# Joined last stage of a decoder kernel: bias through TensorE, norms per four tiles and in steps, scaled weights two tiles later

**Profile.** One profiled execution on the slowest core, in us unless ns is written; L12 is line 12 of the kernel. 1 busy time (PEld: TensorE's weight loads), 2 busy tenths in 40 slices (PEclk: granted clock), 3 DMA queues, 4 the chain that ended last, 5 costly groups with the idle time before them and its releaser, 6 DMA issues. The chain is left out here.

```text
span 2971.8 us, 63208 instructions
## 1 busy us (share of the span) xinstructions
PE 2467.0 (83%) x22704; PEld 1394.3 (47%) x22704; DVE 2471.4 (83%) x5602; ACT 2162.7 (73%) x2728; POOL 654.7 (22%) x1528
## 2 busy tenths in 40 slices
PE   5999997989999688888887878878888888876998
PEld 2333333344444245555555555555555555533665
DVE  5888887866666599999999999999999999956444
ACT  5777775113333389999999999999999999944432
POOL 0000000012222243332333333333333333220000
PEclk9999998799999779989999999899989899978999
DMA  6000000114434589999999999999999999941000
GB/s 188 2 2 1 2 2 2 50 59 115 116 101 120 110 143 175 177 173 179 168 172 184 184 174 176 172 184 174 168 170 183 168 170 181 194 130 39 15 15 22
DMA packets 1114569, 353.97 MB, mean 119 GB/s; under 512 B 1074890, under 2 KB 1088954, under 8 KB 1114324
## 3 DMA queue, kind: packets, MB, share of 16 engines
q1 hardware_dynamic: 1114324, 350.69, 62.2%
HBM read 75.03 MB, written 39.90 MB: 39 GB/s over the span
## 5 line engine op out<-in xcount | busy, mean ns | idle before, releaser
L1232 DVE TENSOR_SCALAR_CACHE_REDUCE p_sc<-p_ps_s 128x1000 f32<-128x1000 f32 x1344 | 1515.9, 1195 | 51.7 <-PE p_ps_s L1134 45.4
L1209 ACT ACTIVATE p_e<-p_sc,p_bias,q_scales 128x3072 uint16<-128x3072 f32 x448 | 1290.9, 2882 | 82.5 <-POOL p_bias L1086 78.1
L1134 PE MATMUL p_ps_s<-p_kT,p_qs 96*128 96x500 bf16 x2688 | 858.2, 403 | 303.6 <-DVE p_sc L1232 284.8
L1162 PEld LDWEIGHTS p_ps_o<-p_vh,p_et 128*128 128x128 f16 (+1 forms) x10528 | 473.0, 98 | 349.3 <-issue 61.7
L1162 PE MATMUL p_ps_o<-p_vh,p_et 128*128 128x32 f16 (+1 forms) x10528 | 477.1, 178 | 9.7 <-DMA p_et<-p_e 4.9
L1134 PEld LDWEIGHTS p_ps_s<-p_kT,p_qs 96*128 96x128 bf16 x2688 | 163.6, 100 | 433.9 <-DVE p_sc L1232 382.1
L1145 PE MATMUL p_ps_t<-identb,p_e 128*128 128x128 bf16 x3360 | 284.1, 231 | 3.0 <-ACT p_et L1193 3.0
L783 POOL TENSOR_TENSOR p_kd<-p_kd,p_part 125x512 f32<-125x512 f32 x48 | 55.5, 1156 | 902.8 <-ACT p_part L835 902.8
L489 PE MATMUL p_ps_u<-p_pair,p_w 128*64 128x448 f32 x896 | 216.9, 583 | 21.8 <-DVE p_pair L320 18.3
L320 DVE TENSOR_SCALAR p_pair<-p_hn,p_hb 128x112 f32<-128x112 f32 x1120 | 218.0, 270 | 4.7 <-issue 2.9
L835 ACT ACTIVATE p_part<-p_kd 125x512 bf16<-125x512 f32 x48 | 30.2, 630 | 255.5 <-DVE p_kd L896 255.5
(11 more groups left out here) (178 smaller groups left out, 2944.8 us busy)
## 6 DMA issues: line engine op xcount, KB each, us to landing
k_parts_T<-p_kTs SPq DMA_DIRECT2D x96, 187.5 KB, 5.7
p_kT<-k_parts_T SPq DMA_DIRECT2D x96, 187.5 KB, 3.2
p_ctxT<-in_ctxT SPq DMA_DIRECT2D x24, 500.0 KB, 4.1
v_rows<-p_vf SPq DMA_DIRECT2D x48, 250.0 KB
p_vf<-v_rows SPq DMA_DIRECT2D x48, 192.0 KB, 3.4
p_et<-p_e SPq DMA_TRANSPOSE x448, 5.3
p_qs<-q_ints_T SPq DMA_DIRECT2D x48, 112.0 KB, 2.5
p_xa<-in_x SPq DMA_DIRECT2D x4, 896.0 KB, 10.4
```

Of the source, the lines that this page charges most:

```text
L1134: ins = pe.matmul(ps_s[:, g % 2, b, 0:MW], qs[:, h % 2, t * P:(t + 1) * P], kT[:, h % 2, g * GW + b * MW:g * GW + (b + 1) * MW], start=Tru ...
L1162: ins = pe.matmul(ps_o[:, h % 2, t * HD:(t + 1) * HD], et[0:rows, par, j, :].bitcast(FP16), vh[0:rows, h % 2, j * HD:(j + 1) * HD], start= ...
L1209: act.activation(e[:, par, lo:hi], sc[:, par, lo:hi], ACT.Exp, bias=bias[:, par:par + 1], scale=sq[:].rearrange("p h t -> p (h t)")[:, ds( ...
L1232: dve.tensor_scalar(sc[:, par, g * GW:(g + 1) * GW].rearrange("p (b n) -> p b n", b=GB), ps_s[:, g % 2, :, 0:MW], 1.0, None, ALU.mult, ALU ...
```

**Timings so far.**

| | before |
|---|---|
| median of 3 runs | 2975.31 us (2974.63 to 2976.67) |
| profiled execution | 2973.6 us, span 2971.8 us |
| mean granted TensorE clock | 0.932 |
| loop over tiles in the last stage | first transpose 2618.78 us, first `up` matmul 2719.20 us |
| blocks of the feed-forward part | from there to 2971.8 us |

**Reference program.**

```python
        out = jnp.transpose(out, (0, 2, 1, 3)).reshape(B, N, C)
        return out @ Wp + bp
...
        def _quantize(w):
            gamma = jnp.mean(jnp.abs(w))
            return jnp.clip(jnp.round(w / (gamma + EPS)), -1.0, 1.0)

        def _bitlinear(x, w):
            return jnp.matmul(x, _quantize(w).T)
        x1 = _bitlinear(x, w1)
        x2 = _bitlinear(x, w2)
        hidden = jax.nn.sigmoid(x1) * x2
        return _bitlinear(hidden, w3)
...
    x = _layernorm(x + _L0_xattn_ref(x, ctx_2048, ...), axis=-1)
    x = _layernorm(x + _L0_ffn_ref(x, L0_ffn_w1, L0_ffn_w2, L0_ffn_w3), axis=-1)
```

**Change tried.**

- Bias: GpSimd's adds of the bias are gone. VectorE splits the bias once into three bf16 rows (high part, rest, rest of the rest) at partitions 0, 32 and 64 of an otherwise zero tile, and each projection begins with a matmul of ones against this tile, into the same PSUM group. VectorE itself waits for the loads of the residual rows. GpSimd keeps the three sums over partitions.
- Norms of the first loop: groups of 2, 4, 4 and 4 tiles where there were seven of 2.
- Norms of the last layernorm: the two row adds at m = 4 and 5 (were 5 and 7), then statistics at m = 6, one Newton step at each of m = 7, 8 and 9, and the normalising at m = 10, where all of the last four was at m = 8.
- Slots: the second matrix is summed and made ternary one tile earlier (4 and 8, were 5 and 9), and the scaled copies come two slots behind the ternary pieces (6, 10, 18, were 5, 10, 17; for the second matrix it was one slot).

```diff
@@ -1313,20 +1313,22 @@
         mass, total, thr = sb("mass", [P, 3 * PC]), sb("total", [P, 3 * PC]), sb("thr", [P, 3, 3])
         stats, mv = sb("stats", [P, RT, 6]), sb("mv", [P, RT, 2])
         stats2, mv2 = sb("stats2", [P, RT, 6]), sb("mv2", [P, RT, 2])
-        rstd, var, tmp = (sb(n, [P, CT]) for n in ("rstd", "var", "tmp"))
+        rstd, var, tmp = (sb(n, [P, 4]) for n in ("rstd", "var", "tmp"))
+        bias, ones = sb("bias", [P, D], BF16), sb("ones", [P, P], BF16)
         yT = sb("yT", [P, 2, DC, P])
         rest = sb("rest", [P, 2, DC, P])
         ps_t, ps_o = pb("ps_t", [P, 2, DC, P]), pb("ps_o", [P, 2, D])
         ps_1, ps_2 = pb("ps_1", [P, 2, 512]), pb("ps_2", [P, 2, 512])
-        names = ("raw1 raw2 yb t tT o y1 n1 xt xh xr xl mass total tern low u sig hid hh left hl od y2 n2 out chain").split()
+        names = ("raw1 raw2 t tT o y1 n1 xt xh xr xl mass total tern low u sig hid hh left hl od y2 n2 out chain bias").split()
         s = {n: sem("s_" + n) for n in names}
         YCUTS = (0, 3, 6, 10, RT)
         s_x = [sem(f"s_x{i}") for i in range(len(YCUTS) - 1)]
 
-        WEIGH, TERNARY, LOWER = (0, 5, 12), (4, 9, 16), (5, 10, 17)
+        WEIGH, TERNARY, LOWER = (0, 4, 12), (4, 8, 16), (6, 10, 18)
         TURN0, TURN1 = 3, 6
         LAST = 2
-        ROWS_AT, LN_AT = (5, 7), 8
+        GROUPS = ((0, 2), (2, 6), (6, 10), (10, 14))
+        ROWS_AT, SPREAD_AT, NEWTON_AT, NORMAL_AT = (4, 5), 6, (7, 8, 9), 10
 
         def pieces(firsts, t):
 
@@ -1362,14 +1364,7 @@
                 pool.partition_all_reduce(total[:, at], mass[:, at], P, bass.bass_isa.ReduceOp.add)\
                     .then_inc(s["total"], 1)
 
-            pool.wait_ge(s_in, 16 * len(loads))
-            for t in range(RT):
-                for i in range(len(YCUTS) - 1):
-                    if t == YCUTS[i]:
-                        pool.wait_ge(s_x[i], 16)
-                pool.tensor_tensor(y[:, t, :], y[:, t, :], bp[:], ALU.add).then_inc(s["yb"], 1)
-                if t == 5:
-                    sum_up(0)
+            sum_up(0)
             sum_up(1)
             sum_up(2)
 
@@ -1386,8 +1381,11 @@
 
                 pe.wait_ge(s["tT"], t + 1)
                 later(pe, s["y1"], t - 1)
+                if t == 0:
+                    pe.wait_ge(s["bias"], 4)
+                pe.matmul(ps_o[:, t % 2, :], ones[:], bias[:], start=True, stop=False)
                 for c in range(DC):
-                    ins = pe.matmul(ps_o[:, t % 2, :], yT[:, t % 2, c, :], wp[:, c, :], start=(c == 0),
+                    ins = pe.matmul(ps_o[:, t % 2, :], yT[:, t % 2, c, :], wp[:, c, :], start=False,
                                     stop=(c == DC - 1))
                 ins.then_inc(s["o"], 1)
 
@@ -1548,25 +1546,42 @@
                 dve.scalar_tensor_tensor(hi, raw[i][:, at], thr[:, 0, i:i + 1], lo, ALU.is_gt, ALU.subtract)\
                    .then_inc(s["tern"], 1)
 
-            def spread(c, st, both):
-
-                for t in (CT * c, CT * c + 1):
+            def spread(lo, hi, st, both):
+
+                for t in range(lo, hi):
                     ins = dve.bn_aggr(both[:, t, :], st[:, t, :])
                 chain.link(ins)
-                at = slice(CT * c, CT * (c + 1))
-                chain.link(dve.tensor_scalar(var[:], both[:, at, 1], EPS, None, ALU.add))
-                chain.link(dve.tensor_scalar(rstd[:].bitcast(mybir.dt.int32), var[:].bitcast(mybir.dt.int32), -0.5, SEED, ALU.mult, ALU.add))
-                for _ in range(3):
-                    chain.link(dve.tensor_tensor(tmp[:], rstd[:], rstd[:], ALU.mult))
-                    chain.link(dve.scalar_tensor_tensor(tmp[:], tmp[:], -0.5, var[:], ALU.mult, ALU.mult))
-                    chain.link(dve.scalar_tensor_tensor(rstd[:], tmp[:], 1.5, rstd[:], ALU.add, ALU.mult))
-
-            def normalise(c, both, signal):
-
-                for u in range(CT):
-                    t = CT * c + u
-                    dve.tensor_scalar(y[:, t, :], y[:, t, :], both[:, t, 0:1], rstd[:, u:u + 1],
-                                      ALU.subtract, ALU.mult).then_inc(signal, 1)
+                n = hi - lo
+                chain.link(dve.tensor_scalar(var[:, 0:n], both[:, lo:hi, 1], EPS, None, ALU.add))
+                chain.link(dve.tensor_scalar(rstd[:, 0:n].bitcast(mybir.dt.int32), var[:, 0:n].bitcast(mybir.dt.int32), -0.5, SEED,
+                                             ALU.mult, ALU.add))
+
+            def newton(n):
+
+                r, t = rstd[:, 0:n], tmp[:, 0:n]
+                chain.link(dve.tensor_tensor(t, r, r, ALU.mult))
+                chain.link(dve.scalar_tensor_tensor(t, t, -0.5, var[:, 0:n], ALU.mult, ALU.mult))
+                chain.link(dve.scalar_tensor_tensor(r, t, 1.5, r, ALU.add, ALU.mult))
+
+            def normalise(t, u, both, signal):
+
+                dve.tensor_scalar(y[:, t, :], y[:, t, :], both[:, t, 0:1], rstd[:, u:u + 1],
+                                  ALU.subtract, ALU.mult).then_inc(signal, 1)
+
+            def split_bias():
+
+                high = rest[:, 1].rearrange("p c n -> p (c n)").bitcast(BF16)[:, 0:D]
+                low = rest[:, 0].rearrange("p c n -> p (c n)")
+                dve.memset(ones[:], 1.0).then_inc(s["bias"], 1)
+                chain.link(dve.memset(bias[:], 0.0))
+                dve.wait_ge(s_in, 16 * len(loads))
+                dve.tensor_copy(bias[0:1, :], bp[0:1, :]).then_inc(s["bias"], 1)
+                chain.link(dve.tensor_copy(high, bp[:]))
+                chain.link(dve.tensor_tensor(low, bp[:], high, ALU.subtract))
+                dve.tensor_copy(bias[32:33, :], low[32:33]).then_inc(s["bias"], 1)
+                chain.link(dve.tensor_copy(high, low))
+                chain.link(dve.tensor_tensor(low, low, high, ALU.subtract))
+                dve.tensor_copy(bias[64:65, :], low[64:65]).then_inc(s["bias"], 1)
 
             def remainder(u):
 
@@ -1585,16 +1600,23 @@
                 if u == CT - 1:
                     chain.link(ins)
 
+            split_bias()
             for t in range(RT):
-                dve.wait_ge(s["yb"], t + 1)
+                for i in range(len(YCUTS) - 1):
+                    if t == YCUTS[i]:
+                        dve.wait_ge(s_x[i], 16)
                 dve.wait_ge(s["o"], t + 1)
                 dve.tensor_tensor(y[:, t, :], y[:, t, :], ps_o[:, t % 2, :], ALU.add).then_inc(s["y1"], 1)
                 dve.wait_ge(s["y1"], t + 1)
                 ins = dve.bn_stats(stats[:, t, :], y[:, t, :])
-                if t % 2 == 1:
-                    chain.link(ins)
-                    spread(t // 2, stats, mv)
-                    normalise(t // 2, mv, s["n1"])
+                for lo, hi in GROUPS:
+                    if t == hi - 1:
+                        chain.link(ins)
+                        spread(lo, hi, stats, mv)
+                        for _ in range(3):
+                            newton(hi - lo)
+                        for r in range(lo, hi):
+                            normalise(r, r - lo, mv, s["n1"])
                 for at in pieces(TERNARY, t):
                     ternary(*at)
                 for u in range(CT):
@@ -1629,14 +1651,21 @@
                     if c >= 1:
                         if m in ROWS_AT:
                             rows(c - 1, ROWS_AT.index(m))
-                        if m == LN_AT:
-                            spread(c - 1, stats2, mv2)
-                            normalise(c - 1, mv2, s["n2"])
+                        if m == SPREAD_AT:
+                            spread(CT * (c - 1), CT * c, stats2, mv2)
+                        if m in NEWTON_AT:
+                            newton(CT)
+                        if m == NORMAL_AT:
+                            for u in range(CT):
+                                normalise(CT * (c - 1) + u, u, mv2, s["n2"])
             behind(MC * NC)
             for u in range(CT):
                 rows(NC - 1, u)
-            spread(NC - 1, stats2, mv2)
-            normalise(NC - 1, mv2, s["n2"])
+            spread(RT - CT, RT, stats2, mv2)
+            for _ in range(3):
+                newton(CT)
+            for u in range(CT):
+                normalise(RT - CT + u, u, mv2, s["n2"])
 
 
 def decoder(nc, a, out):
```

**Outcome.** Run time went down by 1.5%.

| | before | after |
|---|---|---|
| median | 2975.99 us (2974.63 to 2978.74) | 2933.12 us (2927.45 to 2937.97) |
| ratio | | 0.9854, 95% interval 0.9834 to 0.9874 |
| profiled execution | 2973.6 us, span 2971.8 us | 2927.45 us, span 2925.6 us |
| last stage starts (first transpose) | 2618.78 us | 2611.95 us |
| from there to the first `up` matmul | 100.42 us | 77.62 us |

A forecast was written before the change was run, and what follows sets the result against it. The prediction took no engine as full in the loop: ScalarE and TensorE waited behind VectorE, itself slowed by GpSimd; in the blocks TensorE waited for VectorE. Savings of 25 + 8 = 33 us gave 2942 us, range 2930 to 2958.

The forecast's parts named there:

- The term of the blocks: Feed-forward blocks: spreading the layernorm of step 8 over five steps saves 8 of TensorE's 12.6 us of stalls.
- the row adds at steps 4 and 5: Feed-forward blocks: the two adjacent row adds may still stall TensorE a little; no separate size given.
- The term of the loop: Loop over tiles: first `up` matmul near 2693 instead of 2719.20 us, 26 us less; 25 us counted in the sum.
- VectorE's longer last group: End of the loop over tiles: gives back about 1 us of the 26 us saved.
- the holding of TensorE: Loop over tiles: scaled copies still hold TensorE for 1 to 2.5 us at some tiles.
- the forecast's walk: Loop's 14 tiles in the new order: four at TensorE's pace, eight at VectorE's (1.4, 2.6 and 1.7 us parts).
- The price of the bias on TensorE: Projections: a bias matmul adds an estimated 0.2 us a tile; the split starts the first projection about 1.3 us later.
- 5.3 to 5.8 us for projections: Loop before the change: TensorE's eight projection matmuls take this instead of 3.60 us after gaps from ScalarE's waits.
- The case to the other side: Bias split, groups of four and row adds stall TensorE anew; loop keeps 100 us, about 2983 us; slower: chance 0.03.
- three fewer chains of Newton steps: Loop over tiles: removing three of seven Newton chains, about 2.5 us each, saves 7 us.
- GpSimd's interference: Loop over tiles: GpSimd's bias adds slow VectorE's Newton operations from 0.16 to 1.18 us, about eight times, some 8 us.

**Why the prediction was right, and where its terms were mis-sized.**

The prediction said 2942 us (2930 to 2958) and named two savings: 25 us in the loop over tiles and 8 us in the blocks of the feed-forward part. The kernel takes 2933.12 us. The direction and the two places were right, and in the loop the mechanism too; in the blocks a part of the mechanism was missing, and that term was off by more than a factor of two. The sum of 33 us was 10 us short of the measured 42.9. The time stayed inside the range by 3 us, in part by luck: the loop gave 3 us less than forecast and the blocks 10 us more.

**Main cause.** One kind of wait of TensorE shrank and another went. In the loop over tiles, TensorE waited for copies of ScalarE, which stood behind ternary pieces of VectorE; these waits of TensorE fell from 23.3 to 4.9 us, and the part up to the first hidden column from 105.5 to 83.7 us. In the blocks of the feed-forward part, a layernorm done in one go of 3.4 us on VectorE stalled TensorE for 2.53 us in five blocks, and in four of them the clock fell to 1.2 GHz behind the stall; the part behind the first hidden column fell from 247.5 to 230.0 us. With that layernorm (and the two row adds ahead of it) alone put back, this part took 250.4 us and the kernel 2948.16 us instead of 2933.12.

**The term of the blocks: forecast 8 us, measured 17.6.** The step that failed: the forecast took the stalls from the waits row at their own length (8 of 12.6 us) and put no price on the clock behind them. The trace of before, at the second of the five stalls (each row is four matmuls; in brackets the idle time ahead of them):

```profile
2815.74 0.70 PE L1414 MATMUL p_ps<-p_xh,p_t 128*128 128x256 f16 x4 [2.52 <-DVE p_wp L1618]
2816.24 1.06 PE L1414 MATMUL p_ps<-xo,p_t 128*128 128x256 f16 x4
2817.09 1.06 PE L1414 MATMUL p_ps<-p_xh,p_t 128*128 128x256 f16 x4
2817.95 1.06 PE L1414 MATMUL p_ps<-xo,p_t 128*128 128x256 f16 x4
2818.80 0.95 PE L1414 MATMUL p_ps<-p_xh,p_t 128*128 128x256 f16 x4
2819.59 0.60 PE L1414 MATMUL p_ps<-xo,p_t 128*128 128x256 f16 x4
```

The granted clock behind the first stall of the kernel before, where it stayed at 2.4 GHz, and behind this second one (start and end, length, busy time of PE, PEld, DVE, ACT and POOL, granted clock, DMA share, GB/s); behind the other three it was 0.61, 0.62 and 0.64:

```profile
2783.08:2787.48 4.40, 4.40 (x41) 3.93 (x42) 1.99 (x6) 2.34 (x8) 0.00 (x0) 1.00 0.30 115
2815.74:2820.14 4.40, 4.40 (x26) 3.23 (x27) 1.63 (x5) 1.64 (x5) 0.00 (x0) 0.61 0.32 118
```

The five rows behind the stall last 3.85 us (2815.74 to 2819.59) for what takes 2.19 at full clock: 1.7 us more, in no wait row at all, since TensorE is busy then. A block with such a stall lasted 34.3 us, the one block before whose stall left the clock whole 32.67 us, a block without a stall 30.35 us. Both halves show in runs: with the layernorm back in one step there was a stall of 2.53 us in five blocks, the clock fell each time, and the blocks lasted 34.33 us; with its normalising then moved two steps later the stall was 1.62 us, the blocks lasted 31.76 us, and no matmul was slow. The five blocks of the kernel before so lost 18.1 us: 12.6 in the stalls, less 1.1 that came anew elsewhere, and 6.6 by the clock in four of them; the rest of this part gave back 0.5. The Trainium skill (TensorE: Matmul & The Clock Gate, section HAM oscillation — how this bites in real kernels) describes a kernel in which a wait in each tile brings the clock down again each time, and reckons the loss as half of the time at the lower clock. The trace agrees: 3.85 us, nearly all of it slow, lost 1.7, near half. Also, nothing of the stalls stayed, where the forecast had left 4.6 of the 12.6 us: the row adds at steps 4 and 5 were forecast to stall TensorE a little, and with them a transpose waits 0.44 instead of 0.21 us, 0.2 us a block.

**The term of the loop: forecast 25 us, measured 21.8.** The forecast walked the order of tiles and had the first `up` matmul 26 us sooner; it came 22.8 us sooner, and VectorE's longer last group gave back 1.0 us, as forecast. The step that was too small is the holding of TensorE, put at 1 to 2.5 us at some tiles. At the tile behind the norms of the first four-tile group TensorE idled 5.24 us, hardly less than the 5.74 us at the same wait before the change. It waited not for the PSUM tiles of the projection but for the one of a transpose, which VectorE frees by `remainder`, and that operation stood behind the norms of four tiles and a ternary piece. The next projection then took 5.07 instead of 3.60 us, and another one, behind an idle time of 2.35 us, took 5.29. How the missing 3 us divide over these places stays open, as the forecast's walk gives a pace for only twelve of the fourteen tiles (61 of its 74 us). The price of the bias on TensorE was forecast nearly right: 0.2 us a tile, measured 0.22; start 1.3 us later, measured 1.8 (4.63 against 2.82 us behind the first transpose), with the first bias matmul in it.

The forecast read 5.3 to 5.8 us for projections behind ScalarE's waits, but the 5.27 us of its row is the first projection of the stage, ahead of any ternary piece; those behind the waits took 5.1 to 5.8 us.

**The case to the other side.** The forecast's case of a loss had TensorE stalled anew and the loop unchanged, 2983 us. The split of the bias did stall it anew, for 1.2 us, but the wait behind the norms only stayed (5.24 us, 5.74 before), and the waits for ScalarE's copies fell by 18.4 us. Its prices of 2.8 us for fourteen bias matmuls and 1.3 us for the start add up to 2979 us only; the rest of 2983 was not itemised.

**What each part of the loop was worth.** The slots of the weights put back alone in the changed kernel cost 8.7 us, norms in pairs again 5.65 us, and the bias back on GpSimd 1.55 us. Each is a difference of two traces; traces of the same loop differed by up to 1.2 us, so that the last hardly stands out. The new slots let each scaled copy stand two tiles behind its ternary piece instead of one, by moving the copies of the first and third matrix one tile later and the ternary pieces of the second one tile earlier; no copy moved by two tiles. The forecast's 7 us for three fewer chains of Newton steps was near. Its 8 us for GpSimd's interference was real as a cost (6.6 us: seven operations at up to 1.19 instead of 0.16 us with the bias back on GpSimd; the trace of before has seven too, not about eight), but the matmuls and the split of the bias that replace it cost nearly as much. In the old order of slots and groups the move of the bias was worth 6.3 us, so that this 1.55 us holds only for the new one.

**What is not settled.** The profiled parts explain 39.4 of the 42.9 us between the medians. The start of the last stage, behind code that no kernel here changes, moved by up to 12.7 us from trace to trace, and the kernel before had medians of 2975.99, 2973.21 and 2970.43 us in three sets of runs; the last 3.5 us are no more than that. The changed kernel was timed in the first set only. Set against the kernel before in the same set, the layernorm in one step gives up 17.8 of the 42.9 us, the slots put back 8.6, and norms in pairs 7.2. What the move of the row adds to steps 4 and 5 is worth without the spread norm was not run, and neither were the later copies without the earlier ternary pieces of the second matrix.

**What to carry to other kernels.**

Price a stall of TensorE by the matmuls behind it too: in these blocks a stall of 2.5 us cost about 4, one of 1.6 us cost just itself, and the difference stands in no row of waits, only in slow matmuls and the granted clock. These two lengths are no bound for other streams (see below). So when work on VectorE must share a pipeline with TensorE, cut it into pieces that fit under a step, even if that adds nothing but order. In an engine with a fixed order, leave a slot more between a piece of one engine and the work of another that waits for it (here VectorE's ternary pieces and ScalarE's scaled copies), and look in each group that grows longer for a short operation behind it that someone waits for.

**What the runs showed of the hardware.**

- The same stall of TensorE, 2.53 us in a steady stream of matmuls, was followed by slow matmuls in four of five blocks before and in all five with the layernorm back in one step; in the fifth block before the clock stayed whole (32.67 us against 34.3). At 1.62 us it stayed whole in all five. The length of the stall alone did not decide: at the first matmuls of the blocks of the changed kernel an idle time of 2.89 us left the granted clock at 1.00, and in the loop over tiles with the slots of the weights put back it stayed at 1.00 behind two idle times of 2.51 us and fell behind one of 2.03 us (granted 0.64, the projection 5.14 instead of 3.60 us).
- While GpSimd added 128x512 f32 tiles, 1.25 us each, VectorE's operations on 2 or 4 elements mostly took 1.18 to 1.20 us instead of 0.16, one per add, though each engine worked on data of its own. In the same stretch the statistics of a tile (0.69 us) were not slowed. The Trainium skill (SBUF — State Buffer, section Who interferes with whom) states that VectorE operations with two SBUF inputs, and tensor_scalar and copies in some modes, share a port pair with GpSimd under an exclusive lock, and that an operation with one SBUF input outside those modes does not. The trace agrees in both halves.
